# Softmax division moved from the token stages into the attentions, computed on GpSimd

### What does this kernel compute?

```python
x = x + _L0_attn_a_ref(_layernorm(x), W_qkv, W_out)     # causal
x = x + _L0_ffn_ref(_layernorm(x), kernel, bias, a, b)
x = x + _L0_attn_b_ref(_layernorm(x), Wq, Wk, Wv, Wo)   # rope, grouped keys
x = x + _L0_ffn_ref(_layernorm(x), kernel, bias, a, b)

# each attention
attn = softmax(q @ k.T * scale)          # per batch and head, 1024 x 1024
out = (attn @ v) as (b, t, 256) @ W_out.T
# feed-forward: w is kernel rounded to 4 bits
y = x @ w + bias + (x @ a) @ b
```

### What does the change do?

The attentions now divide their own output. For each group, SyncE moves the four rows of sums into a 128 x 32 tile, GpSimd computes the reciprocals by a power of -1 and one Newton step, SyncE stores them to HBM and loads them spread over the rows of the output tile, and GpSimd multiplies. The steps of one group are spread over the windows of the two groups after it, with four output tiles in place of two. Only the divided outputs are stored, as a plain 256 x 1024 array for each batch. The token stages lose the sums, the reciprocals, the spread loads and the division. They load two tiles ahead instead of one. A few semaphores are merged.

```diff
-    RECIP, DIVIDE, ATTEND, FFN = range(4)
+    ATTEND, FFN = range(2)
+    AHEAD = 2
...
-                    rows = attended[bass.ds(b * NG * P, NG * P), cols]
-                    sp.dma_start(sums[k][:, :], rows.rearrange("(h r) (c t) -> h r c t", r=32, c=8)[:, D, :, :])\
-                        .then_inc(loaded[k % 2], 16)
...
+                    sp.dma_start(att[k][:, :, :], attended[bass.ds(b * E, E), half * BANK:(half + 1) * BANK]
+                                 .rearrange("(c p) t -> p c t", p=P)).then_inc(loaded[k], 16)
...
                 def out_projection(t, r, k):
-                    pe.wait_ge(att_ready, t + 1)
+                    pe.wait_ge(loaded[k], 2 * 16 * (r + 1))
...
-                def divide(t, r, k):
-                    wait(pool, offset_ready["a"], t)
-                    pool.wait_ge(wide_loaded[k % 2], 16 * EC * (2 * r + k // 2 + 1))
-                    nc.gpsimd.tensor_tensor(att[k][:, :, :], att[k][:, :, :], recip_wide[k][:, :, :], ALU.mult)\
-                        .then_inc(att_ready, 1)
...
-                    nc.vector.reciprocal(recip[k][:, :], sums[k][:, :]).then_inc(recip_ready, 1)
...
# attention, SyncE
+                def load_sums(group):
+                    out = out_tile[group % NG]
+                    sp.wait_ge(out_copied, HALVES * (group + 1) + 1)
+                    wait(sp, recip_ready, RECIPS * group)
+                    for j in range(G):
+                        row = 2 * D * j + D
+                        sp.dma_start(sums[32 * j:32 * j + 32, :],
+                                     out[row:row + 1, :].rearrange("o (a c) -> o a c", c=32)).then_inc(sums_loaded, 16)
+                def spread_recip(group):
+                    rows = recip_scr[bass.ds(group * G, G), :]
+                    sp.wait_ge(recip_ready, RECIPS * (group + 1))
+                    sp.dma_start(rows.rearrange("j (a c) -> (j a) c", c=32), recip[:, :]).then_inc(recip_stored, 16)
+                    wait(sp, divided, group)
+                    sp.wait_ge(recip_stored, 16 * (group + 1))
+                    sp.dma_start(recip_wide[:, :],
+                                 rows.rearrange("j (o t) -> j o t", o=1).broadcast_to([G, 2 * D, T]))\
+                        .then_inc(wide_loaded, 16)
+                def store(group):
+                    out = out_tile[group % NG]
+                    sp.wait_ge(divided, group + 1)
+                    for j in range(G):
+                        sp.dma_start(out_scr[bass.ds((group * G + j) * D, D), :],
+                                     out[2 * D * j:2 * D * j + D, :]).then_inc(out_stored[group % 2], 16)
...
# attention, SyncE, for each group
+                        if group >= 2:
+                            store(group - 2)
+                        if group >= 1:
+                            spread_recip(group - 1)
                         if not last:
...
-                        store(b, g)
+                        load_sums(group)
...
# attention, GpSimd
+                def divide(group):
+                    out = out_tile[group % NG]
+                    pool.wait_ge(wide_loaded, 16 * (group + 1))
+                    nc.gpsimd.tensor_tensor(out[:, :], out[:, :], recip_wide[:, :], ALU.mult).then_inc(divided, 1)
+                def reciprocals(group):
+                    pool.wait_ge(sums_loaded, 16 * G * (group + 1))
+                    wait(pool, recip_stored, 16 * group)
+                    nc.gpsimd.tensor_tensor(recip[:, :], sums[:, :], minus[:, :], ALU.pow).then_inc(recip_ready, 1)
+                    pool.wait_ge(recip_ready, RECIPS * group + 1)
+                    nc.gpsimd.tensor_tensor(off[:, :], sums[:, :], recip[:, :], ALU.mult).then_inc(recip_ready, 1)
+                    pool.wait_ge(recip_ready, RECIPS * group + 2)
+                    nc.gpsimd.tensor_scalar(off[:, :], off[:, :], -1.0, 2.0, ALU.mult, ALU.add).then_inc(recip_ready, 1)
+                    pool.wait_ge(recip_ready, RECIPS * group + 3)
+                    nc.gpsimd.tensor_tensor(recip[:, :], recip[:, :], off[:, :], ALU.mult).then_inc(recip_ready, 1)
...
                 def window(b, g, last):
+                    group = b * NG + g
                     hide_later_keys(b, g, range(NB // 2))
...
                         split_maxima(b + (g + 1) // NG, (g + 1) % NG)
+                    if group >= 2:
+                        divide(group - 2)
+                    reciprocals(group - 1)
                     hide_later_keys(b, g, range(NB // 2, NB))
```

More of the change, by code:

```diff
@@ L115, in weights_phase @@
         squared, summed = sem("squared"), sem("summed")
-        paired, rooted, bias_step, scaled, high = sem("paired"), sem("rooted"), sem("bias_step"), sem("scaled"), sem("qkv_high")
+        rooted, bias_step, scaled, high = sem("rooted"), sem("bias_step"), sem("scaled"), sem("qkv_high")
         with nc.Block() as block:
@@ L201, in _ @@
                 nc.scalar.activation(norm_a[:, :], sums_a[:, :], ACT.Sqrt).then_inc(rooted, 1)
-                act.wait_ge(paired, 1)
+                act.wait_ge(squared, 5)
                 nc.scalar.activation(norm_b[:, :], pairs_b[:, :], ACT.Sqrt).then_inc(rooted, 1)
@@ L237, in _ @@
                 nc.vector.tensor_reduce(pairs_b[:, :], sums_b[:, :].rearrange("p (m two) -> p m two", two=2),
-                                        AX.X, ALU.add).then_inc(paired, 1)
+                                        AX.X, ALU.add).then_inc(squared, 1)
                 def scales(norm, wide, both, top, inv_top, by_q, by_k, unscale, soft, groups):
@@ L543, in _, with residual_phase @@
                 rounds(body, 3)
-def residual_phase(nc, tag, w, const, x_in, x_out, attended, recip_scr, out_w, project=None):
-    RECIP, DIVIDE, ATTEND, FFN = range(4)
+def residual_phase(nc, tag, w, const, x_in, x_out, attended, out_w, project=None):
+    ATTEND, FFN = range(2)
+    AHEAD = 2
     MULTIPLY = FFN if project else FFN + 1
@@ L570, in residual_phase @@
         x_tile = four("x_tile", [P, SUB, E])
-        sums, recip = four("sums", [P, BANK // 8]), four("recip", [P, BANK // 8])
-        att, recip_wide = four("att", [P, EC, BANK]), four("recip_wide", [P, EC, BANK])
+        att = four("att", [P, EC, BANK])
         x1, x2 = four("x1_", [P, SUB, E]), two("x2_", [P, SUB, E])
@@ L585, in residual_phase @@
         y_ffn = ps("y_ffn", [P, SUB, E])
-        loaded, recip_stored, wide_loaded, x2_stored = sems("loaded"), sem("recip_stored"), sems("wide_loaded"), sems("x2_stored")
-        recip_ready, att_ready, y_att_ready = sem("recip_ready"), sem("att_ready"), sem("y_att_ready")
+        loaded, x2_stored = [sem(f"loaded{k}") for k in range(4)], sems("x2_stored")
+        y_att_ready = sem("y_att_ready")
         x1_ready, x2_ready = sem("x1_ready"), sem("x2_ready")
@@ L591, in residual_phase @@
         std_ready = {m: sem(f"std_ready_{m}") for m in norms}
-        rstd_done = {m: sem(f"rstd_done_{m}") for m in norms}
         offset_ready = {m: sem(f"offset_ready_{m}") for m in norms}
@@ L634, in load @@
                     sp.dma_start(x_tile[k][:, :, :], x_in[bass.ds(row, BANK), :].rearrange("(s p) e -> p s e", p=P))\
[L635 to L654, removed]
+                        .then_inc(loaded[k], 16)
                 def store_x(t, r, k):
@@ L679, in store_v @@
                         .then_inc(v_stored, 16)
-                load(0, 0, 0)
+                for t in range(AHEAD):
+                    load(t, t // 4, t % 4)
                 def body(i, n, u):
-                    ahead, recips = tile_at(i, n, u, RECIP - 1), tile_at(i, n, u, RECIP)
+                    ahead = tile_at(i, n, u, ATTEND - AHEAD)
                     multiply, rotate = tile_at(i, n, u, MULTIPLY), tile_at(i, n, u, ROTATE)
-                    if recips:
-                        store_recip(*recips)
                     if ahead:
                         load(*ahead)
-                    if recips:
-                        spread_recip(*recips)
                     if project and rotate:
@@ L903, in body @@
                 def body(i, n, u):
-                    division, attend = tile_at(i, n, u, DIVIDE), tile_at(i, n, u, ATTEND)
-                    rotate = tile_at(i, n, u, ROTATE)
+                    attend, rotate = tile_at(i, n, u, ATTEND), tile_at(i, n, u, ROTATE)
                     if project and rotate:
                         turn_pairs(*rotate)
-                    if division:
-                        divide(*division)
                     if not project and attend:
@@ L925, in spread_of @@
                     for s in range(SUB):
-                        dve.wait_ge(stats_done[m], SUB * t + s + 1)
+                        dve.wait_ge(stats_done[m], (SUB + 1) * t + s + 1)
                         apart(dve, const["spare"])
@@ L932, in scale_and_offset @@
                     dve.wait_ge(std_ready[m], t + 1)
-                    nc.vector.reciprocal(rstd[m][:, :], std[m][:, :]).then_inc(rstd_done[m], 1)
```

(86 more changed lines are left out.)

10 lines of the change are left out of this document (removed).

### Where does the old version spend its time?

How to read it: one execution, slowest core, us unless ns; L and a number is a source line. 1 busy time by engine, 2 the same in 40 slices (tenths; PEclk the granted TensorE clock), 3 DMA queues, 4 the chain that set the end, 5 groups by cost and what they waited for, 6 DMA issues and landing times. The chain is left out here.

```text
span 5320.1 us, 125582 instructions
## 1 busy us (share of the span) xinstructions
PE 4826.4 (91%) x46168; PEld 1762.4 (33%) x46168; DVE 4719.9 (89%) x9072; ACT 4199.1 (79%) x8044; POOL 1248.4 (23%) x2879
## 2 busy tenths in 40 slices
PE   7978898888888969997899999999999999999587
PEld 4632222222222226774122222222222222222466
DVE  7879999999999948998999999999999999997244
ACT  3538888888888865664699999999999999999333
POOL 0004444344344436776000000000000000000244
PEclk8979999999999989998899999999999999999899
DMA  5742222222222226664011101111110111110465
GB/s 174 244 141 66 70 62 68 68 62 73 62 65 71 62 61 202 200 200 116 23 31 36 37 29 37 29 37 33 33 38 29 37 30 36 38 29 23 144 211 172
DMA packets 364375, 422.41 MB, mean 79 GB/s; under 512 B 113456, under 2 KB 258384, under 8 KB 363760
## 3 DMA queue, kind: packets, MB, share of 16 engines
q1 hardware_dynamic: 363760, 414.38, 26.6%
HBM read 233.73 MB, written 178.26 MB: 77 GB/s over the span
## 5 line engine op out<-in xcount | busy, mean ns | idle before, releaser
L1415 DVE TENSOR_REDUCE b_bank_max<-b_scores 128x2 f32<-128x1024 f32 x2048 | 2339.1, 1218 | 38.8 <-PE b_scores L1257 38.6
L1363 ACT ACTIVATE b_probs<-b_scores_t 128x512 f32<-128x512 f32 x4096 | 2226.7, 597 | 164.0 <-PE b_scores_t L1270 79.3
L1363 ACT ACTIVATE a_probs<-a_scores_t 128x512 f32<-128x512 f32 (+1 forms) x2560 | 1284.1, 555 | 292.4 <-PE a_scores_t L1270 266.8
L1288 PE MATMUL b_out_acc<-b_probs,b_v_ones 128*32 128x256 f32 x16384 | 1309.2, 391 | 45.8 <-issue 24.1
L1409 DVE CUSTOM_DVE_ANT_0 a_added<-a_scores,hide 128x128 bf16<-128x128 f32 (+3 forms) x2048 | 910.1, 487 | 92.8 <-PE a_scores L1257 72.8
L1257 PE MATMUL b_scores<-b_k_ops,b_q_ops 48*128 48x512 f16 x4096 | 793.1, 384 | 44.4 <-DVE b_bank_max L1415 26.1
L1270 PE MATMUL b_scores_t<-b_q_ops,b_k_ops 50*128 50x512 f16 x4096 | 801.0, 387 | 17.0 <-ACT b_probs L1363 14.2
L1288 PE MATMUL a_out_acc<-a_probs,a_v_ones 128*32 128x256 f32 (+1 forms) x10240 | 763.5, 370 | 2.1 <-ACT a_out_tile L1346 2.1
L1206 POOL TENSOR_SCALAR_AFFINE_SELECT a_probs<-a_probs 128x128 f32<-128x128 f32 x2048 | 556.6, 292 | 607.7 <-ACT a_probs L1363 598.1
L1257 PE MATMUL a_scores<-a_k_ops,a_q_ops 48*128 48x512 f16 (+3 forms) x3072 | 521.0, 336 | 129.8 <-DVE a_bank_max L1415 55.1
L1415 DVE TENSOR_REDUCE a_bank_max<-a_scores 128x2 f32<-128x1024 f32 x512 | 624.4, 1219 | 10.7 <-PE a_scores L1257 1.9
(11 more groups left out here) (159 smaller groups left out, 4045.4 us busy)
## 6 DMA issues: line engine op xcount, KB each, us to landing
t_x_tile<-in_x SPq DMA_DIRECT2D x64, 512.0 KB, 4.2
attended_a<-a_out_tile SPq DMA_DIRECT2D x64, 512.0 KB, 3.8
attended_b<-b_out_tile SPq DMA_DIRECT2D x64, 512.0 KB, 2.7
a_q_ops<-q_parts_a SPq DMA_DIRECT2D x384, 64.0 KB, 2.7
a_k_ops<-k_parts_a SPq DMA_DIRECT2D x384, 64.0 KB, 2.8
b_q_ops<-q_parts_b SPq DMA_DIRECT2D x384, 64.0 KB, 2.2
q_parts_a<-t_part SPq DMA_DIRECT2D x128, 128.0 KB, 3.4
k_parts_a<-t_part SPq DMA_DIRECT2D x128, 128.0 KB, 2.7
```

Source lines behind the costliest of these rows:

```text
L1288: mm = nc.tensor.matmul(out_acc[32 * j:32 * j + 32, to:to + queries], v_ones[g][:, i, j % KH, :], probs[(g * NB + n) % NB_BUF][:, j, at:at ...
L1363: nc.scalar.activation(probs[(g * NB + n) % NB_BUF][:, j, 0:WIDTH[n]], scores_t[(G * NB * g + x) % ST][:, 0:WIDTH[n]], ACT.Exp, scale=unsc ...
L1415: ins = nc.vector.tensor_reduce(dst, bank[:, :, 0:hi - lo], AX.X, ALU.max)
```

### How fast was the old version?

| | |
|---|---|
| Time, median of 3 runs | 5321.63 us (5316.67 to 5322.38) |
| Profiled execution | 5321.78 us, span 5320.1 us |
| Busy share of the span: PE, DVE, ACT, POOL | 91%, 89%, 79%, 23% |
| Most of causal attention (230 to 1950 us): PE, DVE, ACT, POOL busy | 1524, 1567, 1375, 641 of 1720 us |
| Most of grouped attention (2500 to 4900 us): the same | 2309, 2350, 2231, 67 of 2400 us |
| Middle of `t2_` (2060 to 2400 us): the same | 340, 331, 232, 269 of 340 us |
| Middle of `t3_` (4990 to 5290 us): the same | 239, 145, 98, 135 of 300 us |
| Last accumulator copy of `b_` starts; first output product of `t3_` starts | 4944.38 us; 4973.04 us |

### Faster or slower?

Change in run time: +3.6%.

The changed kernel takes 5512.14 us (median of 4 runs, 5504.25 to 5515.95) against 5322.01 us for the kernel before on the same chips: slower, ratio 1.0357 with a 95% interval of 1.0339 to 1.0375. The profiled execution spans 5513.3 us.

A forecast was written before the change was run, and what follows sets the result against it. The prediction took a closed loop through the division to bound the last token stage, and TensorE the middle of the other. Its sum was 5321.6 - 50 - 8 + 5 - 6 = about 5263 us, range 5235 to 5300 us.

The forecast's parts named there:

- The last token stage: Last token stage: division leaves the closed loop, a tile falls from 10.06 to 8.5 us, about 50 us less.
- The other token stage: Other token stage: TensorE stays busy, only its waits for ScalarE's copies shrink, about 8 us less.
- The grouped attention: Grouped attention: GpSimd is nearly idle and VectorE limits, so the added work causes no loss.
- The causal attention: Causal attention: division and reciprocals, perhaps 4 us together, mostly fit GpSimd's idle time; about 5 us more over 64 windows.
- The hand-overs: Between each attention's last copy and the next stage's first output product, 28.7 us before: 3 us less each.
- The rival: Causal attention: slow power on GpSimd, late masks, 2 us more per window, about 5385 us; chance of slower 0.07.

### Why was the prediction wrong?

The prediction was 5263 us (5235 to 5300), 59 us faster than before; measured were 5512.14 us against 5322.01, 190 us slower. The main cause is the causal attention, which went from 1568.6 to 1844.4 us because GpSimd fell behind in its windows. Two things held it up, and each was isolated. One is its power of -1, 5.46 us in each window, which made the masks of later keys late; alone it cost 190.7 us. The other is the 512 KB spread of the reciprocals, which made the next values land 9.3 us after their issue where they had landed in 3.1 us, so that GpSimd split the row maxima late; alone it cost 178.9 us. With the power replaced by a multiplication and the spread cut to 16 KB, the causal attention took 1569.0 us and the kernel 5215 us. The token stages' gain was real.

1. **The last token stage: right in mechanism, and too small.** The prediction held that a closed loop through the division set 10.06 us for a tile and that TensorE's 8.5 us would remain, 50 us less. The loop did open, but a tile takes 7.78 us, and the stage from first to last product took 83.4 us less. The term was mis-sized because durations of matmul groups with modelled ends were added up, 8.38 us and gaps, where the distance from start to start counts. About 70 us come from 2.28 us in each of 31 intervals. Most of the rest lies at the start of the stage, where the first three intervals took 21.7 us against 36.4; that this is due to the loads two tiles ahead is likely and was not isolated. The term matters: with both delays removed the kernel took 5215 us, below the range of 5235 to 5300 us, so the forecast would have missed even with the causal attention as it was expected.

2. **The other token stage: about right.** Forecast was 8 us less; it took 5.7 us less.

3. **The grouped attention: right.** No loss was forecast; 2354.1 became 2352.7 us, with the same power, division and spread in each window. It has no masks for GpSimd to be late with, and longer windows, 2354 / 64 = 37 us against 25. In the changed kernel GpSimd still waited there for the row maxima in 62 windows, 654.0 us in all, about 10.5 us each, so it was not behind.

4. **The causal attention: the step that failed.** The prediction put division and reciprocals at "2.35 us plus four small operations, perhaps 4 us together" and expected them to fit, at 5 us for the whole phase. The division was right, 2.36 us. The three small operations were right, about 0.25 us each. The power took 5.46 us where a product of the same 128 x 32 elements takes 0.25 us, 22 times as long, so the block lasted 8.70 us. The room was misread too. The prediction took it from the 4.4 us that GpSimd waits for the row maxima, but this idle time stands ahead of the split of the maxima, and the new work stands behind it. What counts is the idle time between the split and the first mask of the window's second half: 3.85 us in one window, from 1508.04 to 1511.89 us, and 3.4 to 4.0 us in each of 56 windows of the kernel before. A block of about 4 us would just about have fitted, which is luck, as the room was read from the wrong place: with a multiplication for the power and the short spread, the causal attention grew by 0.4 us. The block of 8.70 us didn't fit. In the changed kernel the first of these masks started 9.7 us after the start of the split, from 1521.13 to 1530.82 us, against 4.9 us before. GpSimd's five operations added alone to the kernel before made its causal attention 204 us longer. The Trainium skill's "GPSIMD Engine Reference", section "Engine selection", puts elementwise products and sums of two inputs on GpSimd at about twice VectorE's time. The trace agrees in order of size: GpSimd's product of 128 x 1024 took 2.36 us, and VectorE's addition of 128 x 1024 from PSUM 1.22 us in the same kernel. No run has a power on VectorE, so that ratio was not tested for it; the product's time was simply no guide to the power's.

5. **A second delay that the prediction did not have.** It looked at GpSimd's added work and not at the added DMA. The spread of 512 KB is issued just ahead of the next keys, queries and values. These then land late (values 9.3 us after issue, 3.1 before), and GpSimd's next step, placing the values, stands ahead of the splitting of the maxima. In the window compared, the load was issued no later than in the kernel before; it landed late. With the power replaced alone, 179 us of loss stayed and GpSimd waited 423.6 us for the values; with the spread cut to 16 KB in the same place, they landed in 2.9 us. The Trainium skill's "DMA: Bandwidth & Descriptors", section "Queues, rings and completion order", states that on each DMA engine descriptors are consumed in ring order. The runs agree that the order counts: with the 512 KB spread ahead of them the values landed in 9.3 us, and with the spread issued behind them in 2.9 us.

6. **The clock lengthened the stall.** TensorE's time at the lower clock was in no term. After a wait of 2.66 us eight matmuls took 1.08 us instead of 0.64 us, and the mean granted clock in the causal attention fell from 1.00 to 0.88. How the 276 us divide between waits and clock was not isolated; both went away together.

7. **The hand-overs.** Forecast was 3 us less for each; they took 3.6 and 4.0 us more, with the power and the spread exposed in each. With both cut down they took 21.6 and 21.2 us, against 28.8 and 28.6 before.

8. **The rival was named and priced too low.** "The power is slow on GpSimd, the masks come late" is one of the two delays that happened. It was priced at 2 us a window, and everything slower together got a chance of 0.07. With the short spread the power cost 190.7 / 64 = 3.0 us a window, and with both delays a window grew by 275.8 / 64 = 4.3 us. The chance rested on a guess of the one operation for which no row of the trace had a duration.

### What carries over to other kernels?

An operation that no row of the profile prices is the widest term of a sum, above all when it stands on an engine between a result and work that others wait for: measure it, or put its slow case into the range. Take an engine's idle time at the place where the new work will stand: idle time ahead of a step that waits for data is of no use to work behind that step. Work moved into an engine's idle time also brings its DMAs: ask which load stands behind them in the same queue and what waits for that load. When two delays lie in one chain, undoing one may give back only part (97 or 85 of 276 us here), and only undoing both shows that nothing else is there.

### What did the runs show of the hardware?

- A power on GpSimd over 128 x 32 float32 takes 5.46 us, 22 times a product of the same shape (0.25 us) and 2.3 times a product of 128 x 1024 (2.36 us).
- A spread of 512 KB issued just ahead made a 256 KB load land in 9.3 us instead of 3.1 us. At the end of the grouped attention, where little else moves, the wait for the spread ended 7.9 us after its issue (5229.46 to 5237.36 us).
- Where TensorE waited for masks in nearly every window, for up to 3.6 us in the changed kernel and 1.9 us in the one with the short spread, its mean granted clock in the causal attention was 0.88 and 0.90. With both delays removed its longest wait for VectorE was 0.8 us and the mean 1.00.
